# A small feed-forward laid out by tokens instead of by halves of its inner units

**Profiler page.** One profiled execution on the slowest core, in us unless ns is written; L12 is line 12 of the kernel. 1 busy time (PEld: TensorE's weight loads), 2 busy tenths in 40 slices (PEclk: granted clock), 3 DMA queues, 4 the chain that ended last, 5 costly groups with the idle time before them and its releaser, 6 DMA issues.

```text
span 3728.6 us, 129467 instructions
## 1 busy us (share of the span) xinstructions
PE 3651.5 (98%) x44705; PEld 2370.6 (64%) x44705; DVE 2402.2 (64%) x7842; ACT 2435.1 (65%) x6846; POOL 1605.7 (43%) x4168
## 2 busy tenths in 40 slices
PE   8999999999999999999999999999999999999997
PEld 6666666666566666666666666666666666666664
DVE  4666666666666666666666666766756666666664
ACT  2666667667667666666666666676666676676664
POOL 3444443444444443444434444444434444444443
PEclk9999999999999999999999999999999999999998
DMA  4111111111111112111121111111121111111110
GB/s 164 59 47 56 53 54 61 53 47 61 60 47 61 53 47 68 53 47 61 47 60 58 45 56 53 55 60 53 47 69 53 47 61 53 54 61 53 47 61 27
DMA packets 123905, 212.31 MB, mean 57 GB/s; under 512 B 18177, under 2 KB 50945, under 8 KB 123218
## 3 DMA queue, kind: packets, MB, share of 16 engines
q1 hardware_dynamic: 123218, 203.52, 17.2%
HBM read 134.64 MB, written 34.77 MB: 45 GB/s over the span
## 4 chain that ended last, share of the span: by engine, by line
PE 89%; issue 4%; ACT 3%; POOL 1%; DVE 1%; ACTq 0%; DMA 0%; POOLq 0%; DVEq 0%; SPq 0%
PE d_bank L973 20%; PE pt_bank L1062 13%; PE d_bank L981 12%; PE d_bank L977 11%; PE s_bank L1005 9%; PE pv_bank L1091 9%; PE d_bank L984 3%; PE pv_bank L1094 3%; PE d_bank L991 3%; PE d_bank L966 2%; ACT probs L590 1%; PE pt_bank L1072 1%; PE d_bank L988 1%; ACT qt L578 1%; ACT tails L616 1%
## 5 line engine op out<-in xcount | busy, mean ns | idle before, releaser
L658 ACT ACTIVATE pts<-pt_bank 128x512 f32<-128x512 f32 (+1 forms) x1024 | 596.2, 582 | 1009.0 <-PE pt_bank L1062 1009.0
L973 PE MATMUL d_bank<-ht,wqkv 128*128 128x256 f32 x4160 | 1088.8, 385 | 1.3 <-issue 1.3
L521 POOL TENSOR_SCALAR_AFFINE_SELECT pts<-pts 128x256 f32<-128x256 f32 x896 | 380.2, 424 | 1581.6 <-ACT pts L658 1580.3
L590 ACT ACTIVATE probs<-probs,negm 128x272 f32<-128x272 f32 (+1 forms) x2052 | 1035.7, 506 | 33.8 <-DVE negm L803 33.8
L973 PEld LDWEIGHTS d_bank<-ht,wqkv 128*128 128x128 f32 x4160 | 720.9, 190 | 207.8 <-issue 151.3
L785 DVE COPY_PREDICATED s_bank<-beyond,s_bank 128x512 f32<-128x512 int8 x448 | 311.1, 694 | 590.6 <-PE s_bank L1005 589.5
L803 DVE CUSTOM_DVE_ANT_0 probs<-s_bank,mask_none 128x272 f32<-128x272 f32 x1664 | 635.3, 437 | 57.1
L1062 PEld LDWEIGHTS pt_bank<-ident,probs 128*128 128x128 f32 x3968 | 465.5, 141 | 321.4 <-issue 185.5
L1062 PE MATMUL pt_bank<-ident,probs 128*128 128x128 f32 x3968 | 624.0, 278 | 41.7 <-issue 22.8
L523 POOL TENSOR_SCALAR_AFFINE_SELECT pts<-pts 128x256 f32<-128x256 f32 x1024 | 473.9, 463 | 274.0 <-ACT pts L658 273.8
L981 PE MATMUL d_bank<-wo,ot 128*128 128x512 f32 x1040 | 531.1, 614 | 1.2 <-DVE tmp L827 1.2
(11 more groups left out here) (106 smaller groups left out, 3915.6 us busy)
## 6 DMA issues: line engine op xcount, KB each, us to landing
xin<-in_x SPq DMA_DIRECT2D x66, 512.0 KB, 4.9
x<-in_x SPq DMA_DIRECT2D x66, 512.0 KB, 3.7
out<-x SPq DMA_DIRECT2D x66, 512.0 KB, 2.8
xt<-in_x_t SPq DMA_DIRECT2D x64, 512.0 KB, 3.6
kw<-kw SPq DMA_DIRECT2D x64, 512.0 KB, 4.1
spread<-scr_s SPq DMA_DIRECT2D x64, 256.0 KB, 3.2
gab<-scr_g SPq DMA_DIRECT2D x8, 512.0 KB, 4.2
scr_s<-scale2t SPq DMA_DIRECT2D x256, 0.5 KB
```

The source lines that it names most:

```text
L521: pool.affine_select(out=pair[:, :, FAR, :], in_=pair[:, :, DIAG, :], compare_op=ALU.is_ge, fill=0.0, base=-1, pattern=[[0, 2], [-1, P]], ...
L590: act.activation(probs[:, h, lo:KEPT], probs[:, h, lo:KEPT], ACT.Exp, scale=-1.0, bias=negm[:, tile, h:h + 1], accum_out=sums[:, tile, h:h ...
L658: act.activation(pts[:, h:h + 2, lo:3, :], pt_bank[:, :].rearrange("p (a b n) -> p a b n", a=2, b=2)[:, :, lo - 1:2, :], ACT.Copy).then_in ...
L973: return pe.matmul(bk[:, gi * CH:(gi + 1) * CH], wqkv[:, k, col:col + P], ht[:, par, k, :], start=k == 0, stop=k == KD - 1)
```

**Timings so far.**

| what | measured |
|---|---|
| time, median of 3 | 3728.15 us |
| profiled execution: time / span | 3730.37 / 3728.6 us |
| TensorE (PE) busy | 3651.5 us, 98% |
| PE weight load (PEld) busy | 2370.6 us, 64% |
| VectorE (DVE) busy | 2402.2 us, 64% |
| ScalarE (ACT) busy | 2435.1 us, 65% |
| GpSimd (POOL) busy | 1605.7 us, 43% |
| chain that ended last, by engine | PE 89%, issue 4%, ACT 3%, POOL 1%, DVE 1% |
| granted TensorE clock, mean | 0.989 |
| one weighted sum of VectorE, 128x256 (L836) | 518 ns, 462 of them in the group |
| one down projection's matmuls (L991), 65 rows in, 512 columns | 138.3 us busy, 264 records |
| one residual add of GpSimd, 128x512 (L530) | 1298 ns, 262 of them |

**Reference program.**

```python
sa, ca, ga, sb, cb, gb = (mod[:, i] for i in range(6))    # per batch, from silu(c) @ wmod
h = layernorm(x) * (1 + ca) + sa
x = x + ga * attention(h)                                 # q, k, v, out projections 512 wide
h = layernorm(x) * (1 + cb) + sb
s = einsum('btd,dm->btm', h, Win) + bin                   # 512 -> 64
r = relu(s[..., None] * W1 + b1)                          # 64 -> 64 x 16
g = einsum('btmh,mh->btm', r, W2) + b2                    # 64 x 16 -> 64
x = x + gb * (einsum('btm,md->btd', g, Wout) + bout)      # 64 -> 512
```

**Modification.** The two tiles of 128 tokens now go to the two halves of TensorE's columns: middle unit m of tile 0 lies on partition m, of tile 1 on partition 64 + m. The up projection becomes, for each of its four atoms, a pair of matmuls with 64 output columns and 128 moving columns in place of one with 128 and 256. ScalarE and VectorE then run all 16 inner units on 128x128, with eight relu buffers in place of four. The fold (G) goes, as does VectorE's copy after it; b2 enters with the first weighted sum. The down projection reads the sum itself, with a wout2 whose other half is zero. The bias bout leaves the matmul: once per batch GpSimd forms gb * bout, and once per chunk it adds that to the 128x1024 residual. The list of slots is dealt out anew.

```diff
-DENSE = [("OP0", 2, 86), ("UP", 4, 43), ("OP0", 2, 86), ("QK0", 8, 43), ("QK1", 8, 43), ("OP1", 2, 86), ("G", 1, 53),
-         ("OP1", 2, 86), ("V1", 2, 86), ("DN0", 1, 86), ("V1", 2, 86), ("QK2", 2, 43), ("DN1", 1, 86), ("QK2", 6, 43),
+DENSE = [("OP0", 2, 86), ("UP", 4, 25), ("OP0", 2, 86), ("QK0", 8, 43), ("QK1", 8, 43), ("OP1", 4, 86), ("V1", 2, 86), ("DN0", 1, 86), ("V1", 2, 86), ("QK2", 2, 43), ("DN1", 1, 86), ("QK2", 6, 43),
...
-RELU_AT = [3, 3, 4, 5, 5, 6, 7, 8]
-ACC_AT = [4, 4, 5, 6, 6, 8, 8, 9]
+RELU_AT = [2, 2, 3, 3, 4, 4, 5, 5, 5, 6, 6, 7, 7, 8, 8, 9]
+ACC_AT = [4, 4, 4, 4, 5, 5, 5, 6, 6, 6, 8, 8, 8, 9, 9, 10]
...
-POOL_SLOTS = at_slots(*((8 * q + 6, f"K{q}") for q in range(QUADS)), *((END[x] + 1, x) for x in SUMS),
+POOL_SLOTS = at_slots((8, "GB"), (11, "BIAS"), *((8 * q + 6, f"K{q}") for q in range(QUADS)), *((END[x] + 1, x) for x in SUMS),
...
-        st = sb("st", [P, CH])
-        relu = sb("relu", [P, 4, CH])
-        acc = sb("acc", [P, CH])
-        gt = sb("gt", [M + 1, CH])
+        st = sb("st", [P, P])
+        relu = sb("relu", [P, 8, P])
+        acc = sb("acc", [P, P])
...
+            def gate_bias(s):
+
+                par = pool.snap((s.b + 1) % 2)
+                wait_apart(pool, (gates_loaded, s.b * 16 + (16 + CREDIT_G)))
+                pool.tensor_tensor(gbb[:, bass.ds(par, 1), :], gab[:, bass.ds(par, 1), 1, :],
+                                   boutb[:, :].unsqueeze(1), ALU.mult).then_inc(gbb_done, 1)
+
+            def bias(s):
+
+                par = pool.snap(s.f_col() % 2) if not isinstance(s.b, int) else NB % 2
+                wait_apart(pool, (gbb_done, s.b + (1 if s.first else 2)), (xn_ready, s.n(2, 4)),
+                           (add_done, s.n(4, CREDIT_ADD)), (res_loaded[s.k], s.base(16) + 16))
+                pool.tensor_tensor(x2[:, s.k, :, :], x2[:, s.k, :, :], gbb[:, bass.ds(par, 1), :].to_broadcast([P, 2, D]),
+                                   ALU.add).then_inc(biased, 1)
...
-                    elif j >= 4:
-                        act.wait_ge(acc_done, s.n(NJ, j - 3))
-                    act.activation(relu[:, j % 4, :], st[:, :], ACT.Relu, bias=b1c[:, j:j + 1],
+                    elif j >= 8:
+                        act.wait_ge(acc_done, s.n(NJ, j - 7))
+                    act.activation(relu[:, j % 8, :], st[:, :], ACT.Relu, bias=b1c[:, j:j + 1],
                                    scale=w1c[:, j:j + 1]).then_inc(relu_ready, 1)
...
             def ffn_up(bk, k):
-                return pe.matmul(bk[:, 0:CH], win2[:, k, :], h2t[:, k, :], start=k == 0, stop=k == KD - 1)
-
-            def ffn_hidden(s, bk):
-                pe.wait_ge(acc_done, s.n(NJ, NJ))
-                return pe.matmul(bk[0:M, 0:CH], fold[:, :], acc[:, :], start=True, stop=True)
+                for t in range(2):
+                    rows = slice(t * M, (t + 1) * M)
+                    ins = pe.matmul(bk[rows, 0:P], win2[:, k, rows], h2t[:, k, t * P:(t + 1) * P],
+                                    start=k == 0, stop=k == KD - 1, skip_group_check=True)
+                return ins
 
             def ffn_down(bk, t):
-                return pe.matmul(bk[:, :], gt[0:M + 1, t * P:(t + 1) * P], wout65[:, :], start=True, stop=True)
+                return pe.matmul(bk[:, :], acc[:, :], wout2[:, t, :], start=True, stop=True)
...
                     elif name == "DN0":
-                        pe.wait_ge(*s.taken("G"))
+                        pe.wait_ge(acc_done, s.n(NJ, NJ))
```

More of the change, by code:

```diff
@@ L24 @@
 GROUPS, QUADS, PAIRS = SLOTS // 4, SLOTS // 8, SLOTS // 2
-DENSE = [("OP0", 2, 86), ("UP", 4, 43), ("OP0", 2, 86), ("QK0", 8, 43), ("QK1", 8, 43), ("OP1", 2, 86), ("G", 1, 53),
[1 row of a table removed]
+DENSE = [("OP0", 2, 86), ("UP", 4, 25), ("OP0", 2, 86), ("QK0", 8, 43), ("QK1", 8, 43), ("OP1", 4, 86), ("V1", 2, 86), ("DN0", 1, 86), ("V1", 2, 86), ("QK2", 2, 43), ("DN1", 1, 86), ("QK2", 6, 43),
          ("V2", 4, 86), ("QK3", 2, 43), ("T2a", 1, 44),
          ("QK3", 3, 43), ("T2b", 1, 44), ("QK3", 3, 43)]
-BANKS = (("OP0", "QK1", "G", "V1", "DN1", "V2", "T2a", "T2b"), ("UP", "QK0", "OP1", "DN0", "QK2", "QK3"))
+BANKS = (("OP0", "QK1", "V1", "DN1", "V2", "T2a", "T2b"), ("UP", "QK0", "OP1", "DN0", "QK2", "QK3"))
 ORDER = [name for items in BANKS for name in items]
@@ L83 @@
 ACT_SLOTS = at_slots(*((END[x], x) for x in ORDER if x[0] in "TQV"),
-                     *((RELU_AT[j], f"U{j}") for j in range(8)), *((25 + 2 * h, f"M{h}") for h in range(2)))
+                     *((RELU_AT[j], f"U{j}") for j in range(16)), *((25 + 2 * h, f"M{h}") for h in range(2)))
 DVE_SLOTS = at_slots(*((8 * q + 6, f"I{q}") for q in range(QUADS)), *((8 * q + 4, f"N{q}") for q in range(QUADS)),
-                     *((ACC_AT[j], f"A{j}") for j in range(8)),
-                     *((aside(END[x]), x) for x in ("OP0", "G", "DN0", "OP1", "DN1", "UP")),
+                     *((ACC_AT[j], f"A{j}") for j in range(16)),
+                     *((aside(END[x]), x) for x in ("OP0", "DN0", "OP1", "DN1", "UP")),
                      (9, "LN1"), (12, "Y"), *((z, f"Z{j}") for j, z in enumerate((18, 18, 24, 24))),
                      (aside(END["OP1"] + 2), "LN2"), (aside(END["OP1"] + 5), "X2"))
-POOL_SLOTS = at_slots(*((8 * q + 6, f"K{q}") for q in range(QUADS)), *((END[x] + 1, x) for x in SUMS),
+POOL_SLOTS = at_slots((8, "GB"), (11, "BIAS"), *((8 * q + 6, f"K{q}") for q in range(QUADS)), *((END[x] + 1, x) for x in SUMS),
                       (10, "LN1"), (END["OP1"] + 3, "LN2"))
@@ L115, in attention_block @@
     M = win.shape[1]
-    NJ = w1.shape[1] // 2
-    assert 2 * M == P and WINDOW == CH and CB == 8 and DH == 32 and NJ == 8
+    NJ = w1.shape[1]
+    assert 2 * M == P and WINDOW == CH and CB == 8 and DH == 32 and NJ == 16
     x_rows = x.rearrange("b s d -> (b s) d")
@@ L131, in attention_block @@
         win2 = sb("win2", [P, KD, P])
-        fold = sb("fold", [P, M])
-        wout65 = sb("wout65", [M + 1, D])
+        wout2 = sb("wout2", [P, 2, D])
+        boutb = sb("boutb", [P, D])
+        gbb = sb("gbb", [P, 2, D])
         small = sb("small", [P, 3 * NJ + 2])
         w1c, b1c, w2c = small[:, 0:NJ], small[:, NJ:2 * NJ], small[:, 2 * NJ:3 * NJ]
-        binc, b2c = small[:, 3 * NJ:3 * NJ + 1], small[0:M, 3 * NJ + 1:3 * NJ + 2]
+        binc, b2c = small[:, 3 * NJ:3 * NJ + 1], small[:, 3 * NJ + 1:3 * NJ + 2]
         modt = sb("modt", [P, 4, KD, NB + 2])
@@ L220, in attention_block @@
         add_done, relu_ready, acc_done = sem("add_done"), sem("relu_ready"), sem("acc_done")
+        gbb_done, biased = sem("gbb_done"), sem("biased")
         stored = [sem(f"stored{i}") for i in range(2)]
@@ L314, in attention_block @@
         gate_rows = [tmp[0:NB, i, :] for i in range(2)]
-        SETUP_SILU, SETUP_MOD, SETUP_GATES, SETUP_DVE = 4, 6, 16, 22
+        SETUP_SILU, SETUP_MOD, SETUP_GATES, SETUP_DVE = 5, 7, 17, 21
         SETUP_PE = 6
-        W_LOADS = 14
+        W_LOADS = 16
         CONST = 20
         ZEROED = CONST + 2
-        EPI = ["UP", "OP0", "G", "OP1", "DN0", "DN1", "T2a", "T2b", "UP_", "G_", "DN0_", "DN1_"]
+        EPI = ["UP", "OP0", "OP1", "DN0", "DN1", "T2a", "T2b", "UP_", "DN0_", "DN1_"]
         def epi_item(name):
@@ L350, in _ @@
                 rows = slice(i * M, (i + 1) * M)
-                cols = slice(i * NJ, (i + 1) * NJ)
                 sp.dma_start(win2[:, :, rows], win.rearrange("(k p) n -> p k n", p=P)).then_inc(w_loaded, 16)
-                sp.dma_start(w1c[rows, :], w1[:, cols]).then_inc(w_loaded, 16)
-                sp.dma_start(b1c[rows, :], b1[:, cols]).then_inc(w_loaded, 16)
-                sp.dma_start(w2c[rows, :], w2[:, cols]).then_inc(w_loaded, 16)
+                sp.dma_start(w1c[rows, :], w1).then_inc(w_loaded, 16)
+                sp.dma_start(b1c[rows, :], b1).then_inc(w_loaded, 16)
+                sp.dma_start(w2c[rows, :], w2).then_inc(w_loaded, 16)
                 sp.dma_start(binc[rows, :], bin_.rearrange("(m a) -> m a", a=1)).then_inc(w_loaded, 16)
-            sp.dma_start(b2c, b2.rearrange("(m a) -> m a", a=1)).then_inc(w_loaded, 16)
-            sp.dma_start(wout65[0:M, :], wout).then_inc(w_loaded, 16)
-            sp.dma_start(wout65[M:M + 1, :], bout.rearrange("(a n) -> a n", a=1)).then_inc(w_loaded, 16)
+                sp.dma_start(b2c[rows, :], b2.rearrange("(m a) -> m a", a=1)).then_inc(w_loaded, 16)
+                sp.dma_start(wout2[rows, i, :], wout).then_inc(w_loaded, 16)
+            sp.dma_start(boutb[:, :], bout.rearrange("(o n) -> o n", o=1).to_broadcast([P, D])).then_inc(w_loaded, 16)
             sp.wait_ge(setup_dve, SETUP_GATES)
@@ L473, in _ @@
             pool.memset(scale2[:, :], 0.0).then_inc(const_done, 1)
+            pool.memset(gbb[:, :, :], 0.0).then_inc(gbb_done, 1)
             assert n[0] + 6 == CONST, n[0]
@@ L528, in add @@
                 o = s.k if down else (s.k + 1) % 2
+                if down:
+                    pool.wait_ge(biased, s.n(1, 1))
```

(53 more changed lines are left out.)

**Effect.** New time over old: 1.009, so slower.

The changed kernel took 3761.33 us (median of four, 3759.99 to 3762.39) against 3727.79 us: a ratio of 1.009, 95% interval 1.0072 to 1.0107. It is slower by 0.9%, where 3635 us was predicted.

What follows compares the result with a forecast made beforehand. The prediction took TensorE, busy 98% of the span, to bound the kernel. It summed 3728 - 103 (work taken off TensorE) + 10 (later evictions by ScalarE) = 3635 us, range 3608 to 3672 us.

Steps and rivals of the forecast that it cites:

- the saving on TensorE: Up projection as pairs of half-column matmuls saves 60 us, the dropped fold 43.5 us: together 103 us off TensorE.
- the term for the other engines: Work added beside TensorE: 10 us given back for ScalarE's later evictions of pt_bank, nothing for VectorE and GpSimd.
- The rival in the prediction: Halves do not overlap, relus stay at 0.49 us, transposes held up: time near 3755 us; slower had chance 0.04.

**Why the prediction was wrong.**

**The main cause.** The change made the kernel slower (3761.3 us against 3728) because it put more work on the three engines beside TensorE, in slots (the 32 parts of a step) in which they had no room, and TensorE had to wait for them by more than it had saved. With every second relu and every second weighted sum left out, and GpSimd's bias too, the same matmuls took 3628.0 us: the added work costs up to 133.3 us (3761.3 - 3628.0). It is an upper bound, as that run leaves ScalarE and VectorE less than they had before the change: 8 instructions each on 128x128 in place of 8 on 128x256. Set against what TensorE's starts say that it gave back, some 83 us, the estimate is 116 us (3761.3 - (3728 - 83)).

**What was right in mechanism: the saving on TensorE.** The prediction took 103 us off it, 60 for the up projection and 43.5 for the fold. The up projection went from 139.0 to 74.6 us busy, so the two halves of the columns do work at once, and the fold's 43.5 us went. The size was too large by about 20 us: busy time counts the part of a record that overlaps the next one, and from start to start a step's up projection fell from 1.74 to 1.03 us and the fold was 0.58 us, some 83 us over 64 steps. That the kernel runs in 3628.0 us when the other engines are relieved, 17 us under 3728 - 83 = 3645, fits: of the 102.4 us by which the profiled span of that run is shorter than before the change, 75.6 are busy time of TensorE, and 26.8 are idle time that it had had before. No run shows TensorE slower in the new order of its slots.

**What failed: the term for the other engines.** The prediction gave back 10 us for later evictions by ScalarE, and put VectorE (some 2 us a step more, at 64% busy) and GpSimd (some 2.6 us more, at 43%) at nothing, since neither lay on the chain that ended last. In place of those 10 us stand the 116 us of the estimate above. The added work itself was sized about right: busy time rose by 1.9 us a step on ScalarE, 2.4 us on GpSimd and 3.4 us on VectorE, 1.7 us of these in one copy that GpSimd held up. What failed is that it would be hidden. A share of busy time over the whole span said nothing of the slots in which the relus and sums lie: VectorE's timeline of one step before the change shows no gap there from 1934.68 to 1947.75 us. And the chain before the change only showed who was late before the change. Three parts:

- VectorE's sums. Its list is worked off in order, and 10 of the 16 sums stand ahead of the row maxima of the next heads. In one step VectorE ran from 1953.88 us on without a gap that its timeline shows, and took up scores 2.40 us after TensorE had finished them; in a step before the change it was 0.30 us. Over all steps the median of this lag went from 0.25 to 1.82 us, and to 0.67 us with every second sum left out. In the step shown, 0.87 us of it come from three sums that ran beside a residual add of GpSimd; before the change no sum ran beside one. What this alone costs was not tried. ScalarE's exponentials, the copy of the tails behind them, and TensorE's next transposes into the one bank followed late. Leaving out every second sum alone brought the time to 3715.6 us, 45.7 us less.
- ScalarE's relus. Their size was estimated right: a record fell from 592 to 482 ns, a relu's turn from 0.49 to 0.385 us. Leaving out half of them alone gave 1.6 us, within the scatter of the runs: ScalarE then waited longer for VectorE's row maxima (75.6 us over the run in place of 47.5), and TensorE longer for VectorE's product with the gate (41.4 us in place of 18.1). But once half of the sums and the bias were away, leaving out half of the relus gave 56.7 us. The two engines hand the relus to each other in the same slots, so relieving one shows the other.
- GpSimd's bias. Leaving it out gave 47.5 us (3713.8 us). Moving the same 2.36 us add to slot 1, where VectorE waits for TensorE but for one instruction of 0.35 us, gave 40.6 us (3720.7 us, 0.2% faster than before the change with all work kept), so its cost was nearly all its place: in slot 11 it stood ahead of GpSimd's packing, for which TensorE waited 16.1 us over the run, and ran beside a copy of VectorE's that then took about 2 us in each step (at most 2.15) in place of 0.29. That copy's mean went from 336 ns before the change to 765 ns, and back to 371 ns with the add in slot 1.

The Trainium skill's page "SBUF — State Buffer", section "SBUF: two separate sides", says that VectorE and GpSimd share a pair of ports as an exclusive lock: a GpSimd instruction, or one of VectorE in a two-port mode or (against a GpSimd instruction that reads SBUF) with two inputs in SBUF, holds it to its end, and the other one blocks. The traces agree: the copy ends 0.15 us after the add, at 1.99 us against 0.29 us alone.

**The rival in the prediction.** It named 3755 us, close to what came, but by another way: halves that do not overlap (they do) and relus that stay at 0.49 us (they got shorter). The number was near by luck, as the mechanism was not the one at work; only the holding up of the transposes by "1 us or so" in each step was (46.5 us in 64 waits, 0.73 us each, and by VectorE's lateness).

**The arithmetic that was to hand.** Twice as many instructions on half the columns are not the same work. From 256 to 128 columns a relu's record lost 110 ns of 592, and the median record of a sum 132 ns of 484 (352 left). The sums' mean fell by less, from 518 ns to 422, as it has the ones in it that GpSimd held up. The page "VectorE: DVE Perf Modes" of the Trainium skill, section "The TRN2 errata — SBUF-src ops pay a fixed extra latency per instruction", says that instructions of VectorE and ScalarE with a source in SBUF pay a fixed cost each, not one in proportion to their columns; these rows agree, with 81% of a relu's record and 73% of a sum's left at half the columns.

What stays open: how much of the 133.3 us each of relus, sums and bias costs by itself has no single answer, as the parts do not add (45.7 + 1.6 + 47.5 = 94.8 us alone). Whether VectorE's sums would cost less if they stood behind the row maxima in its list, with all work kept, was not tried.

**What to carry to other kernels.**

When work is moved off the bounding engine, price what it adds elsewhere in the slots where it lands: lay the timelines of the other engines over those slots and look for gaps, as a mean of 64% busy hid 13 us with none here. Price what is taken off the bounding engine by its starts, and not by busy time, in which records overlap. An in-order list makes everything behind the added instructions late, so try them behind what the bounding engine waits for. A GpSimd add can cost VectorE time as well as its own, and the same add can be nearly free in a slot where VectorE is idle (moving it gave 40.6 of its 47.5 us here).

**What was not expected of the hardware.**

- Two matmuls with 64 output columns each on different halves of the array took 283 ns of busy time a pair for 128 moving columns, against 527 ns for one with 128 output and 256 moving columns; from start to start it was some 256 ns against 435.
- A GpSimd add held up VectorE for most of its length, and not only in copies: a copy lost 1.70 us beside an add of 2.36 us, and three weighted sums took 2.13 us beside one of 1.28 us where three just before took 1.26 us.
- A part of TensorE's waits is not in the idle time of its groups: with the same matmuls its busy time was 3610.0 us in the changed kernel and 3575.9 us in the run with the other engines relieved, as neighbouring records overlap and a wait first uses up that overlap.
